# Two exponentials move up in ScalarE's order in the first step of a two-layer kernel

## The diff under test

In ScalarE's `step`, for the begin steps, `exp_q` is called ahead of `round_turned` and `exp_keys` ahead of `round_xn`. The functions themselves skip a unit below 0, so of the begin steps (n = -2, -1, 0) the two calls do something in step 0 alone. The later steps keep their order.

```diff
@@ -651,20 +651,22 @@
                 if begin and n == -2:
                     norm_apply(0, 0)
                     round_weights((0,))
-                round_turned(n + 1, at(i, 1))
                 if begin:
                     exp_q(n, i)
+                round_turned(n + 1, at(i, 1))
                 if begin and n == -1:
                     round_weights((1, 2))
                 if begin and n > -2:
                     norm_apply(n + 2, at(i, 2))
+                if begin:
+                    exp_keys(n, i)
                 round_xn(n, i)
                 rows(value_of(n - 1))
                 if not begin:
                     exp_q(n, i)
                 if not begin:
                     norm_apply(n + 2, at(i, 2))
-                exp_keys(n, i)
+                    exp_keys(n, i)
                 round_kv(n, i, r)
                 round_next(value_of(n + 1))
                 if begin and n == 0:
```

## What the kernel has to compute

```python
xn = _layernorm(x, axis=-1)
qkv = xn @ W
q, k, v = jnp.split(qkv, 3, axis=-1)
q = jax.nn.elu(q) + 1.0
k = jax.nn.elu(k) + 1.0
KV = jnp.einsum('bld,blh->bhd', k, v)
k_sum = k.sum(axis=1)
Z = 1.0 / (jnp.einsum('bld,bd->bl', q, k_sum) + EPS)
V = jnp.einsum('bld,bhd,bl->blh', q, KV, Z)
...
expert_idx = jnp.argmax(logits, axis=-1)   # first layer's top-1 experts, from the same xn
```

## The kernel as it stood

| | before |
|---|---|
| time, median of 3 runs | 510.59 us (508.68 to 511.1) |
| profiled execution | 510.11 us, span 508.2 us |
| PE busy | 494.7 us (97%) |
| DVE busy | 452.9 us (89%) |
| ACT busy | 395.6 us (78%) |
| POOL busy | 319.8 us (63%) |
| chain that ended last | PE 93%, DVE 3%, ACT 1%, issue 1%, DMA 1% |

### One profiled run, no edit

The page is one execution under the profiler, slowest core; times in us unless marked ns, Lnnn a source line. Parts: engine busy times, 40 slices in busy tenths (PEclk is TensorE's granted clock), DMA queues, the critical chain, the costliest instruction groups (busy, mean ns, idle before and its releaser), DMA issues.

```text
span 508.2 us, 11940 instructions
## 1 busy us (share of the span) xinstructions
PE 494.7 (97%) x3599; PEld 462.8 (91%) x3599; DVE 452.9 (89%) x1428; ACT 395.6 (78%) x910; POOL 319.8 (63%) x377
## 2 busy tenths in 40 slices
PE   6899999999999999999999999999999999999996
PEld 5899999999999999889999997898888888888885
DVE  6899999999999988969889948999999999999985
ACT  4878878787878784378988865888888888888885
POOL 5568876767676777454552027777887777877300
PEclk9999999999999999999999999999999999999999
DMA  7942322222222114457878563265665565665411
GB/s 224 254 115 94 113 86 94 85 84 84 84 84 84 43 52 142 175 159 245 249 242 261 184 199 113 74 144 130 137 151 126 129 140 126 144 142 127 103 43 64
DMA packets 59303, 67.70 MB, mean 133 GB/s; under 512 B 11880, under 2 KB 53616, under 8 KB 59248
## 3 DMA queue, kind: packets, MB, share of 16 engines
q1 hardware_dynamic: 44304, 38.69, 25.1%
q0 software_dynamic: 14944, 28.32, 22.3%
HBM read 39.85 MB, written 27.13 MB: 132 GB/s over the span
## 4 chain that ended last, share of the span: by engine, by line
PE 93%; DVE 3%; ACT 1%; issue 1%; DMA 1%; SPq 0%; DVEq 0%
PE q_ps L1524 11%; PE v_ps L1546 11%; PE gu_ps L1181 6%; PE s_ps L1566 6%; PE y_ps L1200 4%; PE k_ps L171 3%; PE m_ps L173 3%; PE m_ps L171 3%; PE k_ps L173 3%; PE m_ps L172 3%; PE k_ps L172 3%; PE t_ps L1157 3%; PE tq_ps L171 3%; PE tq_ps L172 3%; PE t_ps L1537 3%; PE tq_ps L173 3%
## 5 line engine op out<-in xcount | busy, mean ns | idle before, releaser
L1970 POOL DMA_INDIRECT four<-expert_rows,gather_u x64 | 68.5, 1071 | 37.2 <-DMA expert_rows<-y 18.5
L976 POOL DMA_INDIRECT sorted_rows<-xn,row_u x64 | 67.6, 1057 | 17.5 <-issue 14.3
L965 POOL TENSOR_TENSOR xn<-xn 128x512 fp32r<-128x512 f32 x32 | 43.2, 1350 | 30.5 <-ACT xn L581 30.4
L1524 PE MATMUL q_ps<-xt,wqk 128*128 128x256 f32 x256 | 60.6, 379 | 0.2 <-issue 0.2
L1546 PE MATMUL v_ps<-wvo,xt 128*128 128x256 f32 x248 | 58.7, 379 | 0.0
L1524 PEld LDWEIGHTS q_ps<-xt,wqk 128*128 128x128 f32 x256 | 48.5, 190 | 7.2 <-issue 0.7
L1546 PEld LDWEIGHTS v_ps<-wvo,xt 128*128 128x128 f32 x248 | 44.8, 190 | 4.8
L1976 POOL DMA_DIRECT2D res<-in_L_attn_x x26 | 34.9, 1341 | 18.7 <-DVE res L1773 17.1
L227 POOL DMA_DIRECT2D four<-sorted_rows x36 | 20.0, 555 | 39.9 <-PE t_ps L1157 35.0
L1985 POOL TENSOR_TENSOR rstd<-var_eps,neg_half 128x4 f32<-128x4 f32 x32 | 35.6, 1113 | 8.8 <-DVE var_eps L1809 8.7
L171 PE MATMUL tq_ps<-xt,wq 128*128 128x256 f32 x128 | 38.4, 300 | 1.7 <-DVE xt L715 1.7
(11 more groups left out here) (292 smaller groups left out, 1792.7 us busy)
## 6 DMA issues: line engine op xcount, KB each, us to landing
expert_rows<-y SPq DMA_DIRECT2D x35, 256.0 KB, 3.5
four<-in_L_attn_x SPq DMA_DIRECT2D x32, 256.0 KB
out_rows<-att SPq DMA_DIRECT2D x31, 256.0 KB
res<-in_L_attn_x POOLq DMA_DIRECT2D x26, 256.0 KB
four<-sorted_rows POOLq DMA_DIRECT2D x36, 128.0 KB, 3.4
four<-sorted_rows SPq DMA_DIRECT2D x36, 128.0 KB, 3.7
wdn<-in_L_ffn_wd SPq DMA_DIRECT2D x2, 512.0 KB, 7.2
sorted_rows<-res SPq DMA_DIRECT2D x8, 128.0 KB, 5.6
```

The lines of the kernel that those rows point to most:

```text
L965: nc.gpsimd.tensor_tensor(xn2[:, s, 1], xn[:, i], xn2[:, s, 0].bitcast(F32), ALU.subtract).then_inc(g["xn_split"], 1)
L976: nc.gpsimd.indirect_dma_start(out=z.sorted_dram.ap(), out_offset=bass.IndirectOffsetOnAxis(ap=row_u[:, i // CU, k:k + 1], axis=0), in_=xn ...
L1524: m = nc.tensor.matmul(q_ps[:, j, :], wqk[:, k, j * P:(j + 1) * P], xt[:, i % 2, k, :], start=(j == 0 and k == 0), stop=(k == KD - 1), ski ...
L1970: nc.gpsimd.indirect_dma_start(out=moe[:, n % SLOTS, t, :], out_offset=None, in_=z.expert_dram.ap()[0:(z.SLOTS - 1) * P, :], in_offset=bas ...
```

## On the chip

New time over old: 0.9971, so close to no change.

The changed kernel took 508.06 us (median of 10 runs, 507.24 to 509.44) against 509.5 us for the kernel before, timed in 10 runs beside it: ratio 0.9971, 95% interval [0.9958, 0.9985]. It is faster by about 1.4 us; the interval reaches from 0.8 to 2.1 us (0.0015 and 0.0042 of 509.5). The kernel before, given as 510.59 us from 3 runs, was 509.5 us over the 10.

The account below looks back on a forecast made before the run. The prediction took TensorE, busy all the time from 18 us on, as the bound, held by VectorE in unit 0's step. Gains of 1.0 + 0.17, about 1.2 us, led to 509.4 us, range 508.2 to 510.7.

Parts of the forecast that it names:

- the start of the sum: Time of the kernel before, given as 510.59 us from 3 runs, from which the forecast gain was taken.
- the forecast 1.2: Whole gain, all in unit 0's step: 1.0 us at unit 2's turn plus 0.17 us at unit 1's keys.
- the turn of unit 2 comes about 1.0 us earlier: TensorE in unit 0's step: turn starts at about 14.6 us instead of 15.65, then waiting for unit 2's normalisation.
- The price of the keys' wait, 0.17 us: TensorE before unit 1's keys: earlier keys' exponential lets logits be read in time, saving most of 0.17 us.
- keeps its time: ScalarE's rounding of the rows stays at about 15 us, one instruction leaving and one entering ahead; GpSimd's part unchanged.
- The feared end: VectorE's next statistics come ahead of a still queued input load; VectorE stalls in order, time 511.4 us; slower by over 0.5%: 0.05.
- nothing later has a fixed time: After unit 0's step, TensorE at 100% busy carries the gain of about 1.2 us to the end.

## Looking back

### Why the prediction missed, and where the gain comes from

The main cause of the measured gain: TensorE no longer stands idle in unit 0's step. Its 1.23 us ahead of the turn of unit 2 shrank to 0.21, and the wait for the logits behind it went too; the turn of unit 3 comes 1.40 us earlier, measured from the first query matmul of unit 0, and 1.38 us of that are left at the end of the first layer. The two idle times make up 1.19 us of the 1.40; the rest is time that the rows count as busy. The medians differ by 1.44 us (509.5 to 508.06). Of the 1.40 us, 0.84 hang on a second thing: GpSimd's split of unit 0's rows, a subtraction of 128x512 elements, must not begin ahead of VectorE's negated mean, an instruction of two elements a row that stands in VectorE's list ahead of the fill of the keys and the reading of the logits.

- **The forecast time of 509.4 us missed, and so did its range of 508.2 to 510.7; 508.06 lies under it.** The step that failed is the start of the sum, 510.59 us. It was the median of three runs, whose lowest was 508.68; over ten runs the same kernel had 509.5, and in the 35 and 23 runs beside the experiments 509.04 and 508.89. Against the ten runs that is 1.09 us of the 1.34 us miss. The rest, 0.24, is the gain itself, 1.44 against the forecast 1.2, which lies inside the interval of the ratio (0.8 to 2.1 us).
- **That the turn of unit 2 comes about 1.0 us earlier was right**: 1.03 us, and it then waits for the normalised rows, as forecast (0.21 us). With the queries' exponential moved alone it also came at 4.02 us after the first query matmul (5.03 before, 4.00 after). Both of its inputs had to come earlier: with VectorE's fill put behind the split and ScalarE's order left, it came at 4.58 and waited 0.75 us for the normalised rows.
- **The price of the keys' wait, 0.17 us, was too small, and its reason was wrong.** Behind the turn of unit 2 the changed kernel gains a further 0.37 us by the turn of unit 3 (1.40 - 1.03). The prediction said that the earlier keys' exponential lets the logits be read in time. Yet with the queries' exponential moved alone, TensorE waited 0.60 us for the logits and only 0.56 us of the gain was left at the turn of unit 3; so the other half of the change is worth 0.84 us (1.40 - 0.56). It does not earn this by being early. With that half left out, and GpSimd's split of unit 0's rows held back until VectorE had done its mean and variance entries, 1.34 us were gained at the turn of unit 3 (9.04 against 10.38), and the kernel took 508.16 us at a ratio of 0.9979 [0.9969, 0.9989]; in its profiled execution 0.63 us of this were left at the end of the first layer, for a reason of its own (the last point of this list). What the moved exponential does is to keep ScalarE's rounding of the rows, and so GpSimd's split, at its old time (5.13 us after the first query matmul in both kernels), while VectorE's negated mean moves from 5.86 to 4.68 us and is done before the split begins. Moved alone, with the negated mean still late, the keys' exponential brought nothing: 509.1 us, ratio 1.0004 [0.9989, 1.002]. So the two halves, priced at 1.0 and 0.17 us, were worth 0.56 and 0.84; that their sum still came near the measured gain is partly luck.
- **The prediction said that the rounding "keeps its time", and "so GpSimd's part is unchanged"; that was right, but it took it for a neutral remark.** It is what decides. Where GpSimd's split began ahead of the negated mean, VectorE stood in that small instruction until the split ended: 0.58 us in the kernel before, 1.19 with the queries' exponential alone, 1.18 with the keys' alone, 1.17 with the fill moved, against 0.17 in the changed kernel, in the same kernel with seven matmuls added in TensorE's gap, and in both runs with the split held back. The 0.58 stood in the timeline before the change and could have been asked about: the usual duration there is 0.17.
- **The feared end, VectorE held by an input load that is still on its way, did not come in the changed kernel's profiled execution, but it was near.** The statistics in unit 0's step began 3.62 us after the first query matmul instead of 4.80 and met no such load. Those of unit 5, two steps on, began at 12.75 instead of 14.15, about 0.1 us behind the landing of their load. In two of the other profiled executions they had to wait for it: 0.36 us in the changed kernel with seven matmuls added in TensorE's gap, where TensorE did not notice, and 0.59 us with the queries' exponential alone and GpSimd's split held back, where TensorE lost 0.56 us. So the remark that nothing later has a fixed time was too sure. How often the changed kernel meets this in its other executions is not shown.

The Trainium skill, page "SBUF — State Buffer", section "Who interferes with whom", states that VectorE's one-input instructions such as `tensor_scalar` can use the read and write ports that it shares with GpSimd, and that whichever of the two starts first holds them for its whole instruction while the other is blocked, not slowed. The traces agree: in the kernel before, the negated mean ends at 17.06 us and GpSimd's split at 17.04; with the queries' exponential alone it is 17.23 and 17.21. VectorE's fill of the keys, which has one input in SBUF and one in PSUM, ran beside the same split in the changed kernel in its usual 0.68 us.

What stays open: how exactly the local gain comes out at the end of a single run. From the parked-query matmuls at the end of the first layer to the end of the span, the profiled executions took 308.9 us (before), 308.1 (after) and 306.2 to 307.6 in the six other kernels, which are alike there; that spread is larger than the effect. Not run is the kernel before with GpSimd's split held back and nothing else.

### What to carry to other kernels

An instruction that takes several times its usual duration can be a wait that no list of waits shows; look for the GpSimd instruction that ends at the same time, and count it among the things that a new order may move. When two calls change places in an engine's list, follow also what the third call between them releases. A gain of 0.3% should be sized from the difference of two positions, followed to the end of the stage: of 1.34 us at one turn, 0.63 were left there in one execution. And it should be set on a median of many runs: three runs put the kernel before 1.1 us too high.

### What the runs showed of the hardware

- A VectorE instruction of 2 elements a row, usually 0.17 us, took up to 1.19 us beside a GpSimd tensor subtraction of 1.30 us; in the four kernels where it was held (0.58, 1.17, 1.18, 1.19 us) it ended within about 0.03 us of GpSimd's end. Not every small instruction was held: in the kernel before, VectorE's two aggregates of statistics (two elements a row from six) ran wholly inside the same GpSimd instruction (from 16.20 us on, in 15.75 to 17.04) in their usual 0.25 us together.
- It was GpSimd that took longer where VectorE had begun: in the changed kernel GpSimd's power of 2 elements a row, usually 0.70 us, took 1.14 us from 17.23 on, beside VectorE's split of the keys (17.04 to 17.81, two inputs in SBUF). The profile's spans on GpSimd are rough, and no experiment followed this.
- In one execution the twelve query matmuls of unit 0 took about 0.41 us each instead of 0.28 (the first 0.55 instead of 0.36), right behind 1.09 us of idle TensorE, and the matmuls from 14.89 us on 0.28 again; the record shows a granted clock of 1.00 for the stretch. Two other executions had idle times of 1.11 us in the same place and 0.28 us matmuls behind them. The cause was not followed.
